# A new order for the opening and the attention, and the last group of the projection in plain fp32

### What does this kernel compute?

```python
def _layernorm(x, axis=-1, eps=1e-05):
    m = jnp.mean(x, axis=axis, keepdims=True)
    v = jnp.var(x, axis=axis, keepdims=True)
    return (x - m) / jnp.sqrt(v + eps)

def _L0_xattn_ref(pcd_up, pcd_down, Wq, Wk, Wv, Wskip):        # C = 64
    q = jnp.einsum('oc,bcn->bon', Wq, pcd_up)                  # [32, 64, 512]
    k = jnp.einsum('oc,bcm->bom', Wk, pcd_down)                # [32, 64, 128]
    v = jnp.einsum('oc,bcm->bom', Wv, pcd_down)
    energy = jnp.einsum('bcn,bcm->bnm', q, k) / sqrt(C)
    attention = jax.nn.softmax(energy, axis=-1)
    x = jnp.einsum('bnm,bcm->bcn', attention, v)
    skip = jnp.einsum('oc,bcn->bon', Wskip, pcd_up)
    return skip + x

def _L0_ffn_ref(x, A, B, Wr):                                  # A [64, 16, 512], B [64, 512, 16], Wr [64, 512]
    xf = x.reshape(-1, x.shape[-1])
    scores = xf @ Wr.T
    top_vals, top_idx = jax.lax.top_k(scores, 16)
    gates = jax.nn.softmax(top_vals, axis=-1)
    G = jnp.zeros((N, K), xf.dtype).at[jnp.arange(N)[:, None], top_idx].set(gates)
    h = jnp.einsum('nd,krd->nkr', xf, A)
    out = jnp.einsum('nkr,kdr->nd', h * G[:, :, None], B)
    return (out * 2.0).reshape(*prefix, -1)

x = x + jnp.tanh(g_xattn[0]) * _L0_xattn_ref(_layernorm(x), ctx_1024, Wq, Wk, Wv, Wskip)
x = x + jnp.tanh(g_ffn[0]) * _L0_ffn_ref(_layernorm(x), A, B, Wr)
return x                                                       # x [32, 64, 512], ctx_1024 [32, 64, 128]
```

### What does the change do?

Opening: VectorE takes tile 1's statistics and mean between tile 0's maxima, and normalizes tile 1 in two pieces; GpSimd makes tile 1's deviation ahead of all its divisions, which wait for tile 1's normed rows; ScalarE scales the values by tanh in place of VectorE, and does tile 1's exponentials ahead of A's high parts; TensorE has ten more filler matmuls around the skip product. The sums of exponentials go to the PSUM bank of the energies. Attention: the copies of turned probabilities are dealt out anew between VectorE and ScalarE, and the second tile's rows are centred and turned in two parts in place of three. Back half: VectorE makes the low part of A's group 1 and of B's groups 0 and 1, GpSimd makes A's groups 2 and 3 in halves and only B's group 2. B's last group and its gated values are not split: each of its products is one plain fp32 matmul of the raw operands, and their high and low parts are not made. New semaphores, a removed tile and waits that only rename their signal are left out here.

```diff
...
@@ -123,6 +122,7 @@
     gates_t = sb("gates_t", [P, TOK])
     hgt_hi = sb("hgt_hi", [P, KR_CHUNKS, TOK], F32R)
     hgt_lo = sb("hgt_lo", [P, KR_CHUNKS, TOK], F32R)
+    hgt_last = sb("hgt_last", [P, 2, TOK])
     result = per_tile("result", [P, N])
 
     bank = [stack.enter_context(nc.psum_tensor(f"bank{n}", [P, 512], F32)) for n in range(8)]
@@ -138,8 +138,8 @@
     ps_y_first = bank[7]
     ps_y = [[ps_y_first[:, 0:N // 2], ps_y_first[:, N // 2:N]], [bank[3][:, 0:N // 2], bank[1][:, 0:N // 2 + 1]]]
 
-    xf_parts = [[(0, 1), (2, 3)], [(0,), (1,), (2, 3)]]
-    ps_xt = [[bank[2], bank[4]], [bank[0], bank[1], bank[5]]]
+    xf_parts = [[(0, 1), (2, 3)], [(0, 1), (2, 3)]]
+    ps_xt = [[bank[2], bank[4]], [bank[0], bank[5]]]
 
     def part_columns(t, part):
         return slice(xf_parts[t][part][0] * P, (xf_parts[t][part][-1] + 1) * P)
...
@@ -285,12 +287,13 @@
                                         ALU.mult).then_inc(norm_made[t], 1)
 
 
-            def low_a(g):
+            def low_a(g, s):
+                chunks = slice(s * HALVES, (s + 1) * HALVES)
                 pool.wait_ge(a_hi_made, g)
-                nc.gpsimd.tensor_tensor(a_lo[:, g], a_raw[:, g], a_hi[:, g].bitcast(F32), ALU.subtract).then_inc(a_lo_made, 1)
+                nc.gpsimd.tensor_tensor(a_lo[:, g, chunks], a_raw[:, g, chunks], a_hi[:, g, chunks].bitcast(F32), ALU.subtract).then_inc(a_lo_made, 1)
 
             def low_b(j):
-                pool.wait_ge(b_hi_made, j // 2 + 2)
+                pool.wait_ge(b_hi_made, j // 2 + 1)
                 nc.gpsimd.tensor_tensor(b_lo[:, j], b_raw[:, j], b_hi[:, j].bitcast(F32), ALU.subtract).then_inc(b_lo_made, 1)
 
             def low_a0(s):
@@ -299,24 +302,26 @@
                 nc.gpsimd.tensor_tensor(a_lo[:, 0, chunks], a_raw[:, 0, chunks], a_hi[:, 0, chunks].bitcast(F32), ALU.subtract).then_inc(a_lo_made, 1)
 
             deviation_x(0)
+            scale_skip()
+            deviation_x(1)
+            pool.wait_ge(xn_made[1], 2)
             divide(0, 0)
-            scale_skip()
             divide(0, 1)
-            deviation_x(1)
             divide(0, 2)
             divide(0, 3)
-            low_a0(0)
             for q in range(CHUNKS - 1):
                 divide(1, q)
+            low_a0(0)
             pool.wait_ge(wr_hi_made, 1)
             nc.gpsimd.tensor_tensor(wr_hl[:, :, 1], wr_raw[:], wr_hl[:, :, 0].bitcast(F32), ALU.subtract).then_inc(wr_lo_made, 1)
+            pool.wait_ge(xf_made[1], 2)
             low_a0(1)
-            low_a(1)
             deviation_x1(0)
             deviation_x1(1)
             for g in range(2, GROUPS):
-                low_a(g)
-            for j in range(KR_CHUNKS - 2):
+                for s in range(2):
+                    low_a(g, s)
+            for j in range(KR_CHUNKS // 2, KR_CHUNKS - 2):
                 low_b(j)
 
         @block.scalar
@@ -346,19 +351,19 @@
                 act.wait_ge(max_made[t], q + 1)
                 for b in range(2):
                     w = nc.scalar.activation(prob[t][:, q, b, :], ps_e[t][q][:, b * M:(b + 1) * M], ACT.Exp,
-                                             bias=minus_max[t][:, q, b:b + 1], accum_out=prob_sum[t][:, q, b:b + 1])
+                                             bias=minus_max[t][:, q, b:b + 1], accum_out=ps_e[t][q][:, 2 * M + b:2 * M + b + 1])
                 w.then_inc(exp_made[t], 1)
 
             def copy_pt(t, part):
                 first, last = pt_parts[t][part][0], pt_parts[t][part][-1]
                 act.wait_ge(pt_made[t], part + 1)
                 nc.scalar.activation(prob_t[t][:, first:last + 1].rearrange("p q b n -> p (q b n)"),
-                                     ps_pt[t][part][:, 0:(last - first + 1) * 2 * P], ACT.Copy).then_inc(pt_copied[t], 1)
+                                     ps_pt[t][part][:, 0:(last - first + 1) * 2 * P], ACT.Copy).then_inc(pt_copied_act[t], 1)
 
             def center(t, part):
 
                 cols = part_columns(t, part)
-                act.wait_ge(x1_made[t], 1 if t == 0 else 2)
+                act.wait_ge(x1_made[t], 1)
                 nc.scalar.activation(xf[t][:, cols], signed_x1[t][:, cols], ACT.Identity, bias=minus_x1_sum[t][:],
                                      scale=float(N) * x1_sign[t][xf_parts[t][part][0] // HALVES]).then_inc(xf_by_act[t], 1)
 
...
@@ -384,7 +390,8 @@
 
             def high_hg(g):
                 act.wait_ge(hg_made, g + 1)
-                nc.scalar.activation(hgt_hi[:, 2 * g:2 * g + 2].rearrange("p j n -> p (j n)"), ps_h[g][:], ACT.Copy).then_inc(hgt_hi_made, 1)
+                dst = hgt_hi[:, 2 * g:2 * g + 2] if g < GROUPS - 1 else hgt_last[:]
+                nc.scalar.activation(dst.rearrange("p j n -> p (j n)"), ps_h[g][:], ACT.Copy).then_inc(hgt_hi_made, 1)
 
             act.wait_ge(m_made, 1)
             nc.scalar.activation(qk_bd[:], ps_m[:, 0:P], ACT.Copy, scale=float(C) ** -0.5).then_inc(qk_made, 1)
@@ -397,42 +404,43 @@
                     w = nc.scalar.activation(g_bd[own, t, b, :], ps_g[t][own, 0:M], ACT.Copy)
                 w.then_inc(g_copied[t], 1)
             exps(0, 0)
-            exps(0, 1)
             act.wait_ge(vs_in, 16)
             nc.scalar.activation(tanh_g[:], g_both, ACT.Tanh).then_inc(tanh_made, 1)
+            exps(0, 1)
             exps(0, 2)
             exps(0, 3)
+            act.wait_ge(tanh_made, 1)
+            act.wait_ge(v_made, 1)
+            nc.scalar.activation(v[:].rearrange("p t c -> p (t c)"), ps_v[:, 0:TILES * P], ACT.Copy,
+                                 scale=tanh_g[:, 0:1]).then_inc(v_copied, 1)
+            for q in range(CHUNKS):
+                exps(1, q)
+            copy_pt(0, 1)
             high_a0(0)
             high_a0(1)
-            split_a(1)
-            for q in range(CHUNKS):
-                exps(1, q)
             act.wait_ge(wr_in, 16)
             nc.scalar.activation(wr_hl[:, :, 0], wr_raw[:], ACT.Copy).then_inc(wr_hi_made, 1)
-            copy_pt(1, 0)
             copy_pt(1, 1)
             copy_pt(1, 2)
             center(0, 0)
             center(0, 1)
             high_xft(0, 0)
-            center(1, 2)
             high_xft(0, 1)
             high_xft(1, 0)
             high_xft(1, 1)
-            high_xft(1, 2)
+            split_a(1)
             square(0)
             square(1)
             split_a(2)
             split_a(3)
             exp_scores(0)
             exp_scores(1)
-            split_b(3)
             split_b(0)
             split_b(1)
+            split_b(2)
             copy_gates()
             high_hg(0)
             high_hg(1)
-            split_b(2)
             high_hg(2)
             high_hg(3)
 
...
@@ -570,10 +580,14 @@
                 nc.vector.tensor_tensor(hgt_lo[:, own].rearrange("p j n -> p (j n)"), ps_h[g][:],
                                         hgt_hi[:, own].rearrange("p j n -> p (j n)").bitcast(F32), ALU.subtract).then_inc(hgt_lo_made, 1)
 
-            def low_b_last():
-                own = slice(KR_CHUNKS - 2, KR_CHUNKS)
-                dve.wait_ge(b_hi_made, 1)
-                nc.vector.tensor_tensor(b_lo[:, own], b_raw[:, own], b_hi[:, own].bitcast(F32), ALU.subtract).then_inc(last_b_lo_made, 1)
+            def low_a1():
+                dve.wait_ge(a_hi_made, 1)
+                nc.vector.tensor_tensor(a_lo[:, 1], a_raw[:, 1], a_hi[:, 1].bitcast(F32), ALU.subtract).then_inc(a1_lo_made, 1)
+
+            def low_b(g):
+                own = slice(2 * g, 2 * g + 2)
+                dve.wait_ge(b_hi_made, g + 1)
+                nc.vector.tensor_tensor(b_lo[:, own], b_raw[:, own], b_hi[:, own].bitcast(F32), ALU.subtract).then_inc(first_b_lo_made, 1)
 
             def finish(t, n):
                 cols = slice(n * N // 2, (n + 1) * N // 2)
@@ -587,17 +601,15 @@
             normalize(0, slice(P, N))
             largest(0, 0)
             largest(0, 1)
+            statistics(1)
             largest(0, 2)
+            mean(1)
+            reciprocals(0, 0)
             largest(0, 3)
-            reciprocals(0, 0)
-            statistics(1)
+            normalize(1, slice(0, P))
+            normalize(1, slice(P, N))
             reciprocals(0, 1)
-            mean(1)
-            dve.wait_ge(v_made, 1)
-            dve.wait_ge(tanh_made, 1)
-            nc.vector.tensor_scalar(v[:].rearrange("p t c -> p (t c)"), ps_v[:, 0:TILES * P], tanh_g[:, 0:1], None, ALU.mult).then_inc(v_copied, 1)
             reciprocals(0, 2)
-            normalize(1)
             reciprocals(0, 3)
             largest(1, 0)
             largest(1, 1)
@@ -608,9 +620,9 @@
             reciprocals(1, 1)
             copy_pt(0, 1, 1)
             reciprocals(1, 2)
-            copy_pt(0, 2, 3)
             reciprocals(1, 3)
             divide_last()
+            copy_pt(1, 0, 1)
             add_x_first()
             add_x_last(0)
             add_x_last(1)
@@ -620,22 +632,22 @@
             low_xft(0, 1)
             low_xft(1, 0)
             low_xft(1, 1)
```

(42 more changed lines are left out.)

### Where does the old version spend its time?

One profiled execution on the slowest core, in us unless ns is written; L12 is line 12 of the kernel. 1 busy time (PEld: TensorE's weight loads), 2 busy tenths in 40 slices (PEclk: granted clock), 3 DMA queues, 4 the chain that ended last, 5 costly groups with the idle time before them and its releaser, 6 DMA issues.

```text
span 52.7 us, 1184 instructions; the slowest of 8 cores (50.3 to 52.7 us)
## 1 busy us (share of the span) xinstructions
PE 45.3 (86%) x341; PEld 40.5 (77%) x341; DVE 26.8 (51%) x85; ACT 25.7 (49%) x72; POOL 27.4 (52%) x35
## 2 busy tenths in 40 slices
PE   1999899708599999994999999999999999999900
PEld 1999698504477845663799999999999999999800
DVE  0303545992435793679803899918998105012030
ACT  0192081999619954784999299525954000000000
POOL 3400040099690489994078999999999600000000
PEclk9999999999755999999999999999999999999999
DMA  0399679999999995100000000000000000410202
GB/s 0 80 293 143 126 196 289 376 331 324 299 324 330 339 324 196 37 3 0 0 0 0 0 12 0 6 0 0 0 0 0 0 0 12 145 54 27 72 0 100
DMA packets 3030, 5.84 MB, mean 111 GB/s; under 512 B 336, under 2 KB 1872, under 8 KB 3024
## 3 DMA queue, kind: packets, MB, share of 16 engines
q1 hardware_dynamic: 2592, 5.38, 33.6%
q10 hardware_dynamic: 432, 0.39, 2.4%
HBM read 5.24 MB, written 0.52 MB: 110 GB/s over the span
## 4 chain that ended last, share of the span: by engine, by line
PE 70%; DVE 9%; DMA 8%; issue 4%; POOL 2%; ACTq 1%; DVEq 0%; POOLq 0%
DMA ctx_sb<-ctx 8%; PE bank L670 8%; PE bank L769 8%; PE bank L779 7%; PE bank L649 7%; PE bank L647 7%; PE bank L648 7%; PE bank L774 7%; PE bank L707 4%; PE bank L695 4%; DVE minus_max L462 2%; PE bank L809 2%; DVE xf L505 2%; PE bank L739 2%; PE bank L680 2%
## 5 line engine op out<-in xcount | busy, mean ns | idle before, releaser
L647 PE MATMUL bank<-b_hi,hgt_hi 128*128 128x256 f32 x32 | 9.0, 281 | 0.0
L648 PE MATMUL bank<-b_lo,hgt_hi 128*128 128x256 f32 x32 | 9.0, 281 | 0.0
L649 PE MATMUL bank<-b_hi,hgt_lo 128*128 128x256 f32 x32 | 9.0, 281 | 0.0
L294 POOL TENSOR_TENSOR b_lo<-b_raw,b_hi 128x512 fp32r<-128x512 f32 x6 | 8.6, 1460 | 0.0
L284 POOL TENSOR_TENSOR prob_n<-prob,prob_rec 128x256 f32<-128x256 f32 x7 | 4.3, 614 | 6.2 <-DVE prob_rec L474 6.2
L290 POOL TENSOR_TENSOR a_lo<-a_raw,a_hi 128x1024 fp32r<-128x1024 f32 x3 | 7.1, 2386 | 0.0
L348 ACT ACTIVATE prob<-bank,minus_max 128x128 f32<-128x128 f32 x16 | 5.7, 370 | 2.8 <-DVE minus_max L462 2.8
L800 PE MATMUL bank<-const-bfloat16-1.0 128*128 128x128 bf16 x57 | 5.8, 279 | 1.1 <-PEq L32 1.1
L670 PE MATMUL bank<-g_bd,xn 128*128 128x256 f32 x16 | 5.6, 511 | 0.9 <-DVE xn L458 0.9
L800 PEld LDWEIGHTS bank<-const-bfloat16-1.0 128*128 128x128 bf16 x57 | 5.3, 132 | 1.2 <-issue 1.1
L648 PEld LDWEIGHTS bank<-b_lo,hgt_hi 128*128 128x128 f32 x32 | 6.0, 189 | 0.0
(11 more groups left out here) (89 smaller groups left out, 79.7 us busy)
## 6 DMA issues: line engine op xcount, KB each, us to landing
b_raw<-b SPq DMA_DIRECT2D x4, 512.0 KB, 12.4
a_raw<-a SPq DMA_DIRECT2D x3, 512.0 KB, 9.9
a_raw<-a SPq DMA_DIRECT2D x2, 256.0 KB, 7.4
out<-result SPq DMA_DIRECT2D x4, 128.0 KB, 1.7
x_sb<-x ACTq DMA_DIRECT2D x2, 128.0 KB, 4.4
x_sb<-x SPq DMA_DIRECT2D x2, 128.0 KB, 4.9
vs_sb<-vs SPq DMA_DIRECT2D x1, 129.0 KB, 6.4
qk_sb<-qk SPq DMA_DIRECT2D x1, 128.0 KB, 2.7
```

The source lines that it names most:

```text
L294: nc.gpsimd.tensor_tensor(b_lo[:, j], b_raw[:, j], b_hi[:, j].bitcast(F32), ALU.subtract).then_inc(b_lo_made, 1)
L647: nc.tensor.matmul(dst, hi_l, hi_r, start=start, stop=False)
L648: nc.tensor.matmul(dst, hi_l, lo_r, start=False, stop=False)
L649: return nc.tensor.matmul(dst, lo_l, hi_r, start=False, stop=stop)
```

### How long did it take before?

| what | us |
|---|---|
| time, median of 3 (lowest, highest) | 54.56 (54.44, 55.18) |
| time of the profiled execution | 54.59 |
| span of its slowest core (core 2) | 52.7 |
| spans of the cores, 0 to 7 | 51.4, 52.4, 52.7, 50.7, 50.3, 52.6, 51.8, 51.0 |
| granted TensorE clock of the cores, mean | 1.0, 0.967, 0.968, 1.0, 0.995, 1.0, 0.967, 1.0 |
| busy on core 2: PE, DVE, ACT, POOL | 45.3, 26.8, 25.7, 27.4 |

### What was expected?

A front-half dependency chain, then TensorE at full rate, bound the kernel; cores 2 and 5 set the time. Sums of -1.9 and -0.4 us were taken as -0.8: 53.8 us, 8 in 10 between 52.7 and 54.6.

### Faster or slower?

The kernel now needs 4.4% less time.

The changed kernel takes 52.32 us (52.23 to 54.14, 4 runs) against 54.62 us before (4 runs of it, taken together): a ratio of 0.9557, 95% interval 0.9468 to 0.9645, so 2.3 us and 4.4% faster. The forecast was 53.8 us with a range from 52.7. In some executions one core, or a few, take over a microsecond longer than the rest at a clock of 1.0, and the ratios leave the most disturbed runs out.

A forecast was written before the change was run, and what follows sets the result against it.

The forecast's parts named there:

- which core counts: Whole kernel: the slowest core counts, so of -1.9 us on core 2 and -0.4 on core 5 it took -0.8.
- -1.9 us for core 2: Core 2, half clock in tile 1's energies: hidden 3.2 us earlier, less 0.6, 0.5 and 0.2 given back.
- -0.4 us for core 5: Core 5, full clock but late: hidden 1.7 us earlier, less 1.3 us given back.
- core 5's late start: Opening, before the change: core 5's first maximum comes 1.3 us late, 9.87 against 8.53 us on core 2.
- The opening and the exponentials: Front half: tile 1's energies about 1.7 us earlier at full clock; attention's end 3.0 us earlier on core 2, 1.5 on core 5.
- The tail from attention to hidden: Attention's end to hidden: hidden's start 3.2 and 1.7 us earlier, against 3.0 and 1.5 for the attention's end.
- Three terms: Time taken back: plain fp32 0.6 us, wait at the fold of scores about 0.5, B's group 1 low part 0.2.
- Plain fp32: TensorE's eight products: 0.43 us each against three passes of 0.12, costing 8 x 0.075 = 0.6 us.
- The fold of scores: TensorE waits about 0.5 us there, as VectorE's low part of A's group 1 now stands before the score copy.
- The wait inside the projection: Back half: VectorE's low part of B's group 1, between the multiplications, may cost 0.2 us.

### Why was the prediction wrong?

The main cause of the 2.3 us: the way from tile 0's first energy to hidden got shorter, most on the cores that had run tile 1's energies at half clock. On core 2 these energies went from 3.61 to 1.97 us and the whole way from 17.6 to 14.1 us, 3.5 us less; on full-clock cores the way went from 16.2 to 14.1 us, 2.1 less. The back half, from hidden to the end, gave back 1.2 us on core 2 (27.4 to 28.6 us). There that makes -3.5 + 1.2 = -2.3; its span fell by 2.9 us, 0.65 of it because its first energy happened to start that much earlier. In each of 22 executions of the kernel before whose clocks are on record, at least one core had a mean clock of 0.968 or less, and in 19 of them such a core was the slowest; in 22 executions of the changed kernel and its four variants no core was under 0.99. Keeping TensorE busy in the old order, with nothing else changed, also held the clock and gave a ratio of 0.9746 (0.9641 to 0.9851): the clock was about 1.4 us of what the change brought (0.8 to 2.0 by the interval). The other part is the shorter way itself, 2.1 us less the back half's 1.2.

**The step that failed: which core counts.** The prediction summed -1.9 us for core 2, with its half clock, and -0.4 us for core 5, at full clock but late, and took -0.8 because the slowest core counts. That carried core 5's late start over into the changed kernel and let it pull the forecast; the runs show that a late start comes in some executions and does not set the median. With fillers added to the old order and nothing else, which left late starts as they were and took away only the half clock, three of six executions took 52.97 to 53.11 us, where the least of seven before was 54.13; in the other three a core took 51.8 to 52.9 us at full clock, and the time was 53.76 to 54.79. Three of the changed kernel's four executions took 52.23 to 52.39 us, with no core above 50.5. The fourth took 54.14 us, with one core at 52.2 us and a clock of 1.0. If that core began late, which no trace shows, the -0.4 us for a late core was near (52.6 to 52.2 us): the sum fits such an execution, and the error was to let it weigh on the usual one. Before, core 5's chain and then core 2's read:

```profile
1.06 3.49 DMA qk_sb<-qk
4.55 0.14 issue
4.69 0.77 PE bank L804 x2
...
7.31 1.49 PE bank L800 x14
```

```profile
7.07 0.82 PE bank L800 x14
```

An input landed late, TensorE stood still for 0.45 us, and the fourteen fillers behind that took 1.49 us in place of 0.82, although the records still show a granted clock of 1.00 there. What slowed them is not shown: on core 0 TensorE stood still for 0.72 us just ahead of these fillers, and they took 0.82 us. In the changed kernel's profiled execution core 5 began its energies at 7.55 us, not 8.59. Over the eight kernels profiled, energies begin at 8.5 us or later on core 5 in two, on cores 5 to 7 in a third, and nowhere in the other five. Those three have ScalarE's old order and those five the new, but four of 22 executions of the new order have a core at 51.7 to 52.3 us at full clock, so that the order ended the late starts is not shown. The idle stretch ahead of tile 1's energies stands in the order of the program, and on cores 1, 2 and 6 it came with the half clock. It should have carried the sum, and that sum was -1.9. Of the 0.4 us that this sum still lacks, 0.3 is the front half on core 2, 3.5 us in place of 3.2.

**The opening and the exponentials: right.** The forecast had tile 1's energies 1.7 us sooner; they start 4.31 us after the first energy in place of 6.05. It had them at full clock: 1.97 us, not 3.61. It had the attention end 3.0 us earlier on core 2 and 1.5 us on a full-clock core, because ScalarE has more to do ahead of tile 1's last copies: counted from the first energy it ends 3.0 us earlier on core 2 and 1.5 on core 4, as from the start of tile 1's energies to the attention's end full-clock cores went from 7.3 to 7.55 us. Taking only the layer norm ahead gave 0.8 of the 1.7 us; the earlier tanh and the first 128 columns normalized alone came with the rest. The ten fillers bring nothing: without them the kernel took 52.4 us, with no core's clock under 0.99.

**The tail from attention to hidden: mis-sized.** About 0.2 us was allowed for it (hidden's 3.2 and 1.7 us against the attention's 3.0 and 1.5); it is 0.6, from 2.88 us on core 4 to 2.25 (0.5 on core 2, from 2.71 to 2.24). At least 0.4 of it is GpSimd's doing. Before, on core 2, the timeline has

```profile
21.93 2.35 POOL L290 TENSOR_TENSOR a_lo<-a_raw,a_hi 128x1024 fp32r<-128x1024 f32 x1
```

and of the centred tile's instructions there (least, median, greatest duration in ns):

```profile
L505 DVE TENSOR_SCALAR xf<-signed_x,minus_x_sum x2: 274/652/1029, 23.3 to 24.3; 128x128 f32<-128x128 f32 x2
```

One centring piece of 128 columns took 1.03 us and the other 0.27, and the long one ended at 24.38, 0.10 us after GpSimd's subtraction. In the changed kernel GpSimd waits for the centring, and pieces of twice the size take 0.35 us; core 2:

```profile
L513 DVE TENSOR_SCALAR xf<-signed_x,minus_x_sum x2: 348/350/353, 19.7 to 19.9; 128x256 f32<-128x256 f32 x2
```

With a subtraction of 768 columns put on GpSimd at that moment the first piece took 0.76 us, ended 0.15 us after it, and the tail grew by 0.4 us. The last 0.2 us may be the size of that subtraction (1024 columns before) or the centring in two pieces in place of three; neither was run. In the Trainium skill, the page "SBUF — State Buffer", section "Who interferes with whom", says that a tensor_scalar of VectorE in a two-port mode and GpSimd share a port pair, and that the one that comes second is blocked until the first is done. The trace agrees: the slow pieces ended 0.10 and 0.15 us behind GpSimd's end. It does not show the mode of the instruction.

**The back half: right in sum, wrong in two parts.** Three terms were forecast, 0.6 + 0.5 + 0.2 = 1.3 us. Plain fp32: four products of the changed kernel take 1.73 us, 0.43 each against 0.36 for three passes; with the last group split again the kernel took 51.52 us, 0.8 us less by the medians and 0.55 less from hidden to the end on core 0. The fold of scores was to wait 0.5 us behind VectorE's low part of A's group 1, and took 0.08 more. On core 0 ScalarE's high part began as hidden did (21.71 against 21.70 us), and VectorE then had

```profile
22.88 1.23 DVE L585 TENSOR_TENSOR a_lo<-a_raw,a_hi 128x1024 fp32r<-128x1024 f32 x1 [0.47 <-ACT a_hi L336]
24.02 0.42 DVE L530 COPY score_t<-bank 128x256 f32<-128x256 f32 x1
```

The copy ended at 24.44 us, and TensorE was in the product of low by high parts (0.94 us) until 24.75: that product stands between the scores and the fold and hides the low part. The wait inside the projection was put at 0.2 us and is 0.6, in front of its third group. Moving VectorE's low part of B's group 1 ahead of the multiplications left the time at 52.37 us: the wait moved to the projection's start, as that low part took 2.31 us beside GpSimd's subtractions in place of 1.61. So what TensorE waits for there seems to be VectorE's work as a whole rather than one instruction in the wrong place; that reading rests on this one move.

### What carries over to other kernels?

Ask of each cause of slowness in a profile whether it belongs to the program or to this one execution: an idle stretch that the order of instructions makes was on every core here, a late start on one to three cores of some executions; the first belongs in the sum of a forecast, the second in its range. Idle time of TensorE ahead of a stretch cost twice on three of the eight cores, once itself and once by the clock behind it. Where VectorE does short work on the path, look at what GpSimd runs beside it; here, with GpSimd made to wait, the path got 0.6 us shorter, and 0.4 us of that went again when GpSimd had a subtraction to do there.

### What did the hardware show that was not expected?

A 128-column operation of VectorE took 1.03 us beside a GpSimd subtraction and a 256-column one 0.35 us without it. Two 1024-column subtractions of VectorE in a row, both beside GpSimd's, took 1.46 and 2.31 us, and one of GpSimd's 512-column ones took 2.27 us there where others took 1.30: either engine's instruction can be the long one. Fourteen fillers took 1.49 us on a core whose records showed a granted clock of 1.00, and 0.82 us on others: the recorded clock does not show every slow stretch at the start.
